# A decoder layer on one core: queries scaled, block-turned and regrouped through DRAM, with the attention step and its ends reordered

**Profiler page.** How to read it: one execution, slowest core, us unless ns; L and a number is a source line. 1 busy time by engine, 2 the same in 40 slices (tenths; PEclk the granted TensorE clock), 3 DMA queues, 4 the chain that set the end, 5 groups by cost and what they waited for, 6 DMA issues and landing times. The chain is left out here.

```text
span 781.7 us, 12266 instructions
## 1 busy us (share of the span) xinstructions
PE 748.2 (96%) x3774; PEld 625.3 (80%) x3774; DVE 530.9 (68%) x1098; ACT 419.1 (54%) x1564; POOL 365.4 (47%) x331
## 2 busy tenths in 40 slices
PE   6999999799999999999999999999999699999996
PEld 5788788588888888888888888888888577778885
DVE  6776520567677777777777777777778874693636
ACT  4456233665666666666666665766656543323221
POOL 5453523526456456357357356365353649900101
PEclk9999999899999999999999999999999999999999
DMA  9542001223332333333333333333223233300101
GB/s 292 184 162 68 28 15 33 89 87 98 113 108 95 108 102 101 122 99 106 107 111 107 98 105 110 108 97 111 78 83 108 81 109 95 109 0 1 55 0 55
DMA packets 69249, 72.99 MB, mean 93 GB/s; under 512 B 8256, under 2 KB 43200, under 8 KB 69184
## 3 DMA queue, kind: packets, MB, share of 16 engines
q1 hardware_dynamic: 69184, 72.20, 29.6%
HBM read 53.30 MB, written 18.87 MB: 92 GB/s over the span
## 5 line engine op out<-in xcount | busy, mean ns | idle before, releaser
L498 POOL TENSOR_TENSOR q_rstd<-q_ms,neghalf 128x4 f32<-128x4 f32 x64 | 64.6, 1009 | 207.2 <-DVE q_ms L1011 207.2
L766 ACT ACTIVATE sx<-sx,neg_max 128x128 f32<-128x128 f32 x256 | 99.8, 391 | 54.9 <-DVE neg_max L1025 54.9
L650 ACT ACTIVATE at_hi<-bank 128x512 fp32r<-128x512 f32 x64 | 38.4, 600 | 97.5 <-PE bank L1211 97.4
L1020 DVE SCALAR_TENSOR_TENSOR sx<-bank,q_rstd,mask_sb 128x128 f32<-128x128 f32 x256 | 72.0, 343 | 4.6
L1368 PEld LDWEIGHTS bank<-k_t,q_t 128*128 128x128 f32 x512 | 66.8, 191 | 8.4 <-ACT q_t L650 3.6
L1390 PE MATMUL bank<-wo_hi_a,at_hi 128*128 128x512 f32 x176 | 72.7, 413 | 0.0
L1368 PE MATMUL bank<-k_t,q_t 128*128 128x128 f32 x512 | 67.5, 275 | 3.1 <-ACT q_t L650 3.1
L498 POOL TENSOR_TENSOR rstd<-ve,neghalf 128x1 f32<-128x1 f32 (+1 forms) x18 | 11.8, 654 | 124.0 <-DVE ve L980 118.3
L1349 PE MATMUL bank<-wq_hi_a,x_hi 128*128 128x512 f32 x176 | 69.4, 394 | 0.0
L1351 PE MATMUL bank<-wq_hi_a,x_lo 128*128 128x512 f32 x176 | 69.3, 394 | 0.0
L1350 PE MATMUL bank<-wq_lo_a,x_hi 128*128 128x512 f32 x176 | 69.2, 393 | 0.0
(11 more groups left out here) (188 smaller groups left out, 2124.3 us busy)
## 6 DMA issues: line engine op xcount, KB each, us to landing
p_dram<-p_b SPq DMA_DIRECT2D x64, 256.0 KB, 2.0
pt<-p_dram SPq DMA_DIRECT2D x256, 64.0 KB, 2.0
raw<-wq_t SPq DMA_DIRECT2D x32, 256.0 KB, 2.8
raw<-wo_t SPq DMA_DIRECT2D x32, 256.0 KB, 2.8
raw<-w SPq DMA_DIRECT2D x24, 256.0 KB, 2.7
cols<-x_cols SPq DMA_DIRECT2D x8, 256.0 KB, 3.1
ctx_raw<-ctx_t SPq DMA_DIRECT2D x8, 256.0 KB, 4.3
wk_raw<-wkv_t SPq DMA_DIRECT2D x8, 256.0 KB, 4.8
```

What stands on the lines that cost most here:

```text
L498: return pool.tensor_tensor(dst, src, neghalf[:, 0:n], ALU.pow)
L650: return act.activation(dst, src, ACT.Copy)
L766: ins = act.activation(sx[:, h, :], sx[:, h, :], ACT.Exp, bias=neg_max[:, h:h + 1], accum_out=esum[:, h:h + 1])
L1020: ins = dve.scalar_tensor_tensor(out=sx[:, h, :], in0=pb[0][:, bass.ts(h, P)], scalar=q_rstd[:, t % 2, h:h + 1], in1=mask_sb[:], op0=ALU.m ...
```

**Old kernel.**

| what | value |
|---|---|
| time, median of 3 (lowest, highest) | 781.35 us (779.53, 782.66) |
| the profiled execution: its time, its span | 783.43 us, 781.7 us |
| granted TensorE clock, mean | 0.991 |
| busy: TensorE / VectorE / ScalarE / GpSimd | 748.2 / 530.9 / 419.1 / 365.4 us |
| moved by DMA | 72.99 MB, mean 93 GB/s |
| mask and factor on scores, 128x128 (4 a step) | 343 ns |
| maximum of a row, 128x512 | 686 ns |
| normalising of probabilities, 128x512 | 831 ns |
| block transpose, 128x512, in the loop | 712 ns |
| adding the projection (from PSUM), 128x512 | 686 ns |
| reciprocal; wait ahead of it for the exponentials, each step | 178 ns; 1.1 us |
| exponentials, 128x128 (4 a step) | 391 ns |
| ScalarE copy from PSUM, 128x512 | 595 to 600 ns |
| store of probabilities; each of four loads, issue to landing | 2.0 us; 2.0 us |

**Computes.**

```python
q = (hidden_states @ q_proj_w.T).reshape(B, Q, 32, 128).transpose(0, 2, 1, 3)
k = (ctx @ k_proj_w.T)...; v = (ctx @ v_proj_w.T)...     # 8 heads, each repeated 4 times
q = rmsnorm(q, q_norm_w); k = rmsnorm(k, k_norm_w)        # over the 128 of a head
scores = einsum("bhqd,bhkd->bhqk", q, k) * 128**-0.5 + attention_mask
attn = softmax(scores)
out = einsum("bhqk,bhkd->bhqd", attn, v).transpose(0, 2, 1, 3).reshape(B, Q, 4096)
return out @ o_proj_w.T
...
x = layernorm(x + self_attn(x)); x = layernorm(x + xattn(x, ctx)); x = layernorm(x + ffn(x))
```

**Change tried.**

- The queries are no longer copied and transposed on TensorE. VectorE multiplies them, out of PSUM, by the rmsnorm's factor, turns them in 32x32 blocks, and SyncE stores them to DRAM and loads them back in four pieces, so that a matmul of scores has 4 heads by 32 tokens as its 128 rows instead of one head by 128 tokens. This runs three to four steps ahead of the scores.
- The mask is held in that layout, and VectorE adds it in one instruction. ScalarE scales the probabilities by the reciprocal sum instead of VectorE. The attention output comes out of PSUM with heads in the outer dimension, contiguous.
- Step i on TensorE is now scores(i), project_out(i-3), attend(i-2), queries(i+4).
- At the head, the turning of x, the values and the first queries are interleaved, and the values of the last two batches are computed inside steps 0 and 1. At the end, the last steps, the second turning of x and the first expert are put in another order. SBUF places, the order of weight loads and of their splitting are changed to match.

```diff
+            def q_out(t):
+                n = t % 2
+                sp.wait_ge(s.q_blocked, t + 1)
+                after(sp, s.q_in_dma[n], 16 * NB * (t // 2))
+                sp.dma_start(q_dram[n], q_b[:]).then_inc(s.q_out_dma[n], 16)
+            def q_in(t):
+                n = t % 2
+                sp.wait_ge(s.q_out_dma[n], 16 * (t // 2 + 1))
+                after(sp, s.s_done, t - 1)
+                blocks = q_dram[n].rearrange("(i c) (j f) -> j c i f", i=NB, j=NB)
+                for j in range(NB):
+                    sp.dma_start(q_t[NR * j:NR * j + NR, n], blocks[j]).then_inc(s.q_in_dma[n], 16)
...
             for i in range(NT):
                 g, j = i // B, i % B
                 p_out(i)
-                p_in(i)
...
+                p_in(i)
+                if i + 4 < NT:
+                    q_out(i + 4)
+                if i + 3 < NT:
+                    q_in(i + 3)
```

```diff
 ScalarE
+            def normalise(t):
+                act.wait_ge(s.s_rsum, t + 1)
+                for h in range(R):
+                    ins = act.activation(sx[:, h, :], sx[:, h, :], ACT.Copy, scale=rsum[:, h:h + 1])
+                ins.then_inc(s.p_normed, 1)
...
             for i in range(NT):
+                if i + 3 < NT:
+                    square_q(i + 3)
+                exps(i)
+                if i == 1:
+                    save_values(B - 2)
                 if i >= 2:
                     save_attention(i - 2)
-                exps(i)
-                if i + 1 < NT:
-                    save_q(i + 1)
+                normalise(i)
                 if 1 <= i < LAST:
                     save_p(i - 1)
-                if i + 2 < NT:
-                    copy_q(i + 2)
-                    square_q(i + 2)
```

```diff
 VectorE
+            def norm_q(t):
+                dve.wait_ge(s.q_rsqrt, t + 1)
+                after(dve, s.q_blocked, t)
...
+                dve.tensor_tensor(q_n[:].rearrange(heads, h=R), pb[Q_BANKS[t % 2]][:].rearrange(heads, h=R),
+                                  q_rstd[:, t % 2, :].unsqueeze(2).to_broadcast([P, R, P]), ALU.mult).then_inc(s.q_normed, 1)
+            def block_q(t):
+                dve.wait_ge(s.q_normed, t + 1)
+                after(dve, s.q_out_dma[(t - 1) % 2], 16 * ((t + 1) // 2))
+                dve.transpose(out=q_b[:].rearrange("p (j h r) -> p h j r", j=NB, h=R),
+                              in_=q_n[:].rearrange("p (h j c) -> p h j c", h=R, j=NB)).then_inc(s.q_blocked, 1)
...
             def scores(t):
-                for h in range(R):
-                    ins = dve.scalar_tensor_tensor(out=sx[:, h, :], in0=pb[0][:, bass.ts(h, P)],
-                                                   scalar=q_rstd[:, t % 2, h:h + 1], in1=mask_sb[:],
-                                                   op0=ALU.mult, op1=ALU.add)
-                ins.then_inc(s.s_masked, 1)
+                dve.tensor_tensor(sx[:], pb[0][:].rearrange("p (i k) -> p i k", i=NB), mask_sb[:],
+                                  ALU.add).then_inc(s.s_masked, 1)
...
             for i in range(NT):
-                b = i - NT + 6
-                if i + 1 < NT:
-                    mean_q(i + 1)
+                b = i - NT + 5
                 scores(i)
+                if i + 3 < NT:
+                    mean_q(i + 3)
+                row_max(i)
+                if i + 3 < NT:
+                    norm_q(i + 3)
+                    block_q(i + 3)
+                row_recip(i)
+                if i >= 3:
+                    add_o(i - 3)
+                if b >= 1:
+                    ln_apply(2 + b, b - 1)
                 if i >= 2:
                     attention_rest(i - 2)
-                if b >= 1:
-                    ln_apply(2 + b, b - 1)
-                normalise(i)
                 block_probs(i)
                 if 1 <= i < LAST:
                     p_rest(i - 1)
-                if i >= NT - 4:
-                    x2_rest(i - NT + 4)
-                if i >= 2:
-                    add_o(i - 2)
```

```diff
 TensorE
-            def turn_q(t):
...
-                for h in range(R):
-                    ins = pe.transpose(pb[5][:, bass.ts(h, P)], q_n[:, t % 2, h, :], ident[:])
             def scores(t):
                 g, b = t // B, t % B
-                pe.wait_ge(s.q_saved, t + 1)
-                after(pe, s.s_masked, t)
-                for h in range(R):
-                    ins = pe.matmul(pb[0][:, bass.ts(h, P)], q_t[:, t % 2, h, :], k_t[:, g, bass.ts(b, P)],
+                pe.wait_ge(s.q_in_dma[t % 2], 16 * NB * (t // 2 + 1))
...
+                for i in range(NB):
+                    ins = pe.matmul(pb[0][:, bass.ts(i, P)], q_t[:, t % 2, i, :], k_t[:, g, bass.ts(b, P)],
                                     start=True, stop=True)
...
-            queries(0)
-            values(B - 1, 0)
-            turn_q(0)
-            values(B - 1, 1)
-            queries(1)
+            for i in range(3, 7):
+                turn_x(2 * i - 6)
+                turn_x(2 * i - 5)
+                if i > 3:
+                    queries(i - 4)
+                if i < 6:
+                    values(i, 0)
+                    values(i, 1)
+            queries(3)
             for i in range(NT):
                 scores(i)
+                if i < 2:
+                    values(B - 2, i)
+                    values(B - 1, i)
+                if i >= 3:
+                    project_out(i - 3)
                 if i >= 2:
                     attend(i - 2)
-                if i + 2 < NT:
-                    queries(i + 2)
-                if i >= NT - 4:
-                    turn_x2(i - NT + 4)
-                if i + 1 < NT:
-                    turn_q(i + 1)
-                if i >= 2:
-                    project_out(i - 2)
+                if i + 4 < NT:
+                    queries(i + 4)
+                if i >= NT - 3:
+                    turn_x2(i - NT + 3)
```

More of the change, by code:

```diff
@@ L158, in __init__ @@
         self.x_dma = [sem(f"x_dma{i}") for i in range(2)]
+        self.q_out_dma = [sem(f"q_out_dma{i}") for i in range(2)]
+        self.q_in_dma = [sem(f"q_in_dma{i}") for i in range(2)]
         self.p_out_dma = [sem(f"p_out_dma{i}") for i in range(2)]
@@ L260, in build @@
         assert cur[0] == at["wv_hi"]
[L261 to L265, removed]
+        wq_b, wo_slots = {}, {}
+        for n in range(2 * KT):
+            hl, m = ("hi", "lo")[n % 2], n // 2
+            wo_slots[m, hl] = sb(f"wo_{hl}{m}", [P, D], F32R)
+            if m < 2:
+                wq_b[4 + m, hl] = sb(f"wq_{hl}{4 + m}", [P, D], F32R)
+            else:
+                wo_slots[2 + m, hl] = sb(f"wo_{hl}{2 + m}", [P, D], F32R)
+        assert cur[0] == at_k_only
+        v_hi = sb("v_hi", [P, B, P], F32R)
+        v_lo = sb("v_lo", [P, B, P], F32R)
+        sx = sb("sx", [P, NB, P])
         p_b = sb("p_b", [P, R * P])
+        pt = sb("pt", [P, 2, R * P])
         pt_hi = sb("pt_hi", [P, R * P], F32R)
@@ L270, in build @@
         at_lo = sb("at_lo", [P, R, P], F32R)
[L271 to L279, removed]
+        q_n = sb("q_n", [P, R * P])
+        q_b = sb("q_b", [P, R * P])
+        q_t = sb("q_t", [P, 2, NB, P])
         def wq_slot(m):
@@ L303, in build @@
         place(place(at["k_t"], 1, w2_hi, w2_lo, "w2"), 2, w1_hi, w1_lo, "w1")
-        place(at["wo_hi_a"], 2, w2_hi, w2_lo, "w2")
-        cur[0] = at["wo_hi_b"]
+        place(at["wv_lo"], 2, w2_hi, w2_lo, "w2")
+        cur[0] = at["wv_hi"]
         y_raw = sb("y_raw", [P, 4, D])
+        b2_b = sb("b2_b", [P, E, D])
+        gt = sb("gt", [P, 43, B])
+        onehot = sb("onehot", [P, 2, E, B])
+        choice = sb("choice", [P, 2, E, B])
+        coef = sb("coef", [P, E, B])
+        assert cur[0] <= at["wv_lo"]
         cur[0] = at["v_all"]
@@ L330, in build @@
         X2_BANKS = (7, 7, 2, 7, 2, 7, 2, 6)
-        Q_BANKS = (2, 3)
+        Q_BANKS = (2, 5)
         PV_BANK = 6
@@ L377, in _ @@
                 (qn_c[:], col(qn_w)), (kn_c[:], col(kn_w)),
-                (mask_sb[:], mask), (b1_sb[:], b1_t), (gate_raw[:], gate_c),
+                *((mask_sb[NR * h:NR * h + NR], mask.rearrange("(i r) k -> r i k", i=NB)) for h in range(R)), (b1_sb[:], b1_t), (gate_raw[:], gate_c),
                 (gw_last[:], one(gate_last).to_broadcast([P, E])), (gb_sb[:], one(gate_bias).to_broadcast([P, E])),
@@ L435, in load_ff @@
                     sp.dma_start(raw[:, n % 4, :], (w1, w2)[w][e, k * P:(k + 1) * P, :]).then_inc(s.ff_dma[n % 4], 16)
-            load_wq(4)
-            load_wq(5)
+            load_wq(0)
+            load_wq(1)
+            load_wo(0)
+            load_wo(1)
+            for m in range(2, 6):
+                load_wq(m)
+            q_out(0)
+            q_in(0)
+            q_out(1)
+            q_in(1)
+            q_out(2)
+            q_in(2)
+            q_out(3)
             for i in range(NT):
@@ L441, in _ @@
                 p_out(i)
-                p_in(i)
-                if j == 0 and g < G - 1:
+                if i == 0:
+                    load_wo(2)
```

(201 more changed lines are left out.)

64 lines of the change are left out of this document (21 added, 43 removed).

**Effect.** Run time went down by 3.5%.

The kernel after takes 754.15 us (median of 4 runs, 753.6 to 754.19), that of before 780.44 us (median of 4 runs beside them, 779.16 to 782.66). The ratio is 0.9649, with a 95% interval of 0.9627 to 0.9672: 3.5% faster. The profiled executions have spans of 752.5 and 781.7 us.

A forecast was written before the change was run, and what follows sets the result against it. TensorE was taken to set the loop's time: 781.35 - 26 (transposes and switch) - 6 (the two ends) = 749 us, taken as 751 because the followers sit closer to the limit; 8 times in 10 between 739 and 768.

The forecast's parts named there:

- The first term, transposes and switch: TensorE's steady loop: four query transposes (0.35 us) and one saved switch (about 0.05) go, 0.40 us a step, 26 us.
- the two ends: Ahead of and behind the loop: reordering wins back half of TensorE's idle 5.1 and 7.3 us, about 6 us.
- The loop's term: TensorE's steady loop: transposes and a saved switch leave, 0.40 us a step, 26 us over 64 steps.
- 2 us of caution: Whole kernel: 751 us taken instead of the summed 749, as VectorE and ScalarE now sit closer to the limit.
- The followers: VectorE and ScalarE in the loop: about 5.7 and 4.9 us a step, both under the new 7.1 us.
- the chain through both: Loop, mask to block transpose through VectorE and ScalarE: itself about 6.8 us long, an estimate, beside a 7.1 us step.
- The strongest way to the other side: In-order DMA issuing: 6.8 us round; store landing 1.5 us later makes steps 8.2, kernel about 815 us; slower by over 0.5%: 0.11.

**Why the prediction was right.**

Predicted were 751 us (739 to 768) and a faster kernel; measured were 754.15 us, and 0.9649 of the time before.

**The main cause is the four 128x128 fp32 transposes of the queries that left TensorE.** TensorE has next to no gap in the steady loop before and none after, so a step is the sum of its instructions: 7.51 us before and 7.03 after, and 0.48 us over 64 steps is 31 us. With these transposes alone dropped from the old kernel, and the waits on them, it took 752.87 us, 1.3 us less than the whole change; with four transposes of the identity a step, which nothing reads, put into the new one, it took 779.66 us. The new route, the new order and the four steps of lead, taken together, brought nothing that these runs can tell from zero; they are the means of doing without the transposes and still having the queries turned, and they fit into time that the other engines had. Whether one of them gains what another loses was not run.

**The first term, transposes and switch, was too small.** The prediction read 0.35 us for the transposes and took 0.05 us for a saved switch from 128-wide to 512-wide work, 0.40 us a step and 26 us. The traces give 0.48 us a step, 31 us. The 512-wide matmul behind 128-wide fp32 work starts its successor 0.32 us later where 0.23 is usual, which is 0.09 us, and the prediction took about half of that for no reason that the rows gave. The remaining 0.04 us is in the eleven matmuls behind: from the first of the twelve projection matmuls to what follows them it is 2.86 us behind transposes and 2.82 behind scores. Nor is the 0.09 us only a matter of where they stand: with the transposes right ahead of the scores they still cost 0.47 us a step.

**The step that failed is the one on the two ends: "should win back half, about 6 us".** The prediction took it that another order of the work ahead of the loop and behind it would win back half of the 12.4 us for which TensorE idles there. On balance the ends won nothing. TensorE's idle time over the whole kernel is 33.5 us before and 33.4 after. The profiled executions differ by 29.2 us, 1.5 less than 64 steps of 0.48 us, so the ends cost about 2 us where 6 were to be won.

At the head a little was won. Up to the scores of step 9 TensorE idles 13.7 us instead of 15.9. The idle time that the prediction read there (5.1 us in 120 to 165 us) was not ahead of the loop but in its first steps, in waits for the copied queries (3.1 us) and the first probabilities (2.0 us). The profile lists them by what TensorE was about to do and what it waited for, with us in total, times and the longest:

```profile
PE bank L1368 <- ACT q_t L650: 3.1, 2, 1.8
PE bank L1211 <- DVE pt_lo L869: 2.0, 1, 2.0
```

Behind them the granted clock was at its lower level for some 6 us (mean 0.77 in 150 to 165 us), and after the change it was not (1.00). From the start of the gates' matmuls (the gates choose the experts) to the end another 2.0 us were won.

The drain, the loop's last steps, lost it again. From the scores of step 60 to the gates TensorE's listed waits rose from 8.5 to 12.3 us, and this stretch is 3.6 us longer, though TensorE has less to do in it: 12 projection matmuls more, but 24 query matmuls and 12 transposes fewer, about 4 us less by an estimate from their starts in the loop. It is busy for 48.2 us all the same, after 48.4, as the granted clock is lower there (0.89 against 0.97 on average): behind waits of up to 5.0 us it stands near 0.5, the 1.2 GHz level, and a matmul starts 0.43 us after the last where 0.23 is usual. So the waits account for 3.8 us, and the clock takes what the smaller work would have given.

Why the waits rose is shown in part. Dropping the transposes from the old order left this stretch at 57.5 us (57.0 before), and the new kernel with four idle transposes a step took 57.7 us with them ahead of the queries and 58.9 with them ahead of the scores; the new kernel without them takes 60.6. Each is one profiled execution. So neither the new order nor the shorter step alone gives the 3.6 us. There the last queries are already done, four steps ahead, so TensorE has less to put under each step's softmax and round trip through DRAM; before, the queries of steps 62 and 63 still filled it. That reading fits, but no run moved the last queries, so it is argued and not shown.

**That the total was close is luck.** The loop's term was 5 us too small and the ends' about 8 too large, so their errors cancelled to 3 us, and 2 us of caution, which no row gave, took most of that away. By the medians the gain is 26.3 us, 3 less than between the profiled executions, and 751 us was 3 us too low.

**The followers kept up.** VectorE and ScalarE were expected at 5.7 and 4.9 us of a 7.1 us step; in 200 to 560 us they are busy 283.1 and 257.2 us in 51.2 steps of 7.03 us, 5.5 and 5.0 us. ScalarE's four scalings take 1.27 us, for 0.83 us of VectorE before. The expectation that the chain through both, an estimated 6.8 us, sits just under the step fits with TensorE never waiting there; no run tests it.

**The strongest way to the other side was the right one to fear.** It was that the engine that issues the DMAs in order has a round of about 6.8 us, and that a store landing 1.5 us later would make the step follow it. The landing of the store rose only from 2.0 to 2.3 us with 46% more bytes moved (72.99 to 106.74 MB), so it did not come true. (Its price came out low: 6.8 and 1.5 us make a round of 8.3, 1.2 over the forecast step, and 64 of those on 749 us are about 826, not 815.) But the margin is thin: with each load of turned queries cut in two, 1.85 us more of issuing for the same bytes, the kernel took 846.62 us and a step 8.47 us, so about 0.4 us of a round was all that was free.

**What to carry to other kernels.**

Where TensorE has no gap and its order is fixed, a step costs the distance between starts of its instructions, so taking work off it pays in full in the steady part for as long as nothing else becomes the limit (0.48 us a step here, the same 7.03 us with either order); price that first by dropping the work alone, before building the new route. Work that is moved to DMA is also paid in the issuing engine's time, here by the number of loads and not by their bytes: count a whole round of issues and waits, and compare it with the step. Fetching further ahead may take filler away from the last steps (not shown here, but the drain grew by 3.6 us), so look at the drain of a pipeline apart from its steady part, and at the granted clock behind its waits.

**What the runs showed of the hardware.**

- Four back-to-back 128x128 fp32 transposes of 0.27 us each in the records take 0.35 us from the first one's start to that of the 512-wide matmul behind them, 0.43 us to that of the fp32 128-wide scores, and 0.47 to 0.48 us of a step in all. The Trainium skill, "TensorE: Matmul & The Clock Gate", Part 4 (PE-mode transpose), gives about 275 ns for a 128x128 bf16 transpose inside one kernel. The trace of the kernel before agrees for a single record, of fp32 data (271 ns on average), but in a row they overlap, and an estimate of 4 x 275 ns from that page, 1.1 us a step, would be more than twice what was lost.
- A DMA of a quarter of the block (64 KB) took SyncE about 0.45 us to issue (four in 1.82 us) and one of half that size, 32 KB, 0.46 us (eight in 3.67 us): between these two the size did not matter, the number did.
- With the turned queries going through DRAM as well, and a DMA share in the loop of 0.60 instead of 0.34, the 256 KB store of the probabilities landed in 2.3 us (median) instead of 2.0, and the 64 KB loads in 2.0 to 2.1.
- Behind TensorE's wait of 4.99 us in the drain, matmuls 512 wide started 0.42 to 0.43 us apart at a granted clock of 0.52 (591.7 to 598.4 us), against 0.23 us at 1.00 in the loop.
